# Folding head 0's probability sum and the first gate row's partial sum to 64 partitions in an AdaLN transformer block

## What was changed

The fold starts with head 0 instead of head 1 (`FOLD_FROM`), so that `fold`, `upper_half` and the side by side halves hold for head 0's sum too. The partial sum of the first gate row stays in its bank; ScalarE copies its upper 64 partitions, VectorE adds them, ScalarE makes the high half behind the exponentials of head 0, and VectorE the low half behind that of head 1's keys. Its matmul with the ones has one pass.

```diff
-FOLD_FROM = 1
+FOLD_FROM = 0
...
-        upper = prob[0:F, 0, :]
+        upper, ga_upper = prob[0:F, 0, :], prob[0:F, 1, :]
...
+            def ga_upper_half():
+
+                act.wait_ge(s_part, KT * (ROW_GA + 1))
+                act.activation(ga_upper, ps[BANK_SUM][F:P, :], ACT.Copy).then_inc(s_gaupper, 1)
+
+            def ga_hi():
+                act.wait_ge(s_gafold, 1)
+                act.activation(part_hl[0:F, HI, :], ps[BANK_SUM][0:F, :], ACT.Copy).then_inc(s_parthi, 1)
...
             wqk_hi(1)
-            part_hi(0)
+            ga_upper_half()
             wv_hi(1)
...
                 exps(u)
                 if u == 0:
+                    ga_hi()
                     wqk_hi(2)
...
-                if PART_OF.get(u) in (ROW_GA, ROW_GB):
+                if PART_OF.get(u) == ROW_GB:
...
-                    dve.scalar_tensor_tensor(total if j < KT - 1 else part, row_in[r][:, j, :], by(j), total,
+                    dve.scalar_tensor_tensor(total if j < KT - 1 or r == ROW_GA else part, row_in[r][:, j, :], by(j), total,
...
+            def ga_fold():
+
+                dve.wait_ge(s_gaupper, 1)
+                dve.tensor_tensor(ps[BANK_SUM][0:F, :], ps[BANK_SUM][0:F, :], ga_upper, ALU.add).then_inc(s_gafold, 1)
+
+            def ga_lo():
+                dve.wait_ge(s_parthi, 1)
+                dve.tensor_tensor(part_hl[F:P, HI, :], ps[BANK_SUM][0:F, :], as_f32(part_hl[0:F, HI, :]),
+                                  ALU.subtract).then_inc(s_partlo, 1)
...
-                if ends in (ROW_GA, ROW_GB):
+                if ends == ROW_GA:
+                    ga_fold()
+                if ends == ROW_GB:
                     part_lo((ROW_GA, ROW_GB).index(ends))
...
                     k_lo(u + 1)
                 else:
                     sum_last()
+                if ends == ROW_GA:
+                    ga_lo()
                 if folds(u):
                     fold(u)
...
-                    for p in (LO, HI):
-                        ins = pe.matmul(ps[BANK_SUM][:, :], ones_r[:, :], part_hl[:, p, :], start=p == LO, stop=p == HI)
+                    passes = (HI,) if r == ROW_GA else (LO, HI)
+                    for p in passes:
+                        ins = pe.matmul(ps[BANK_SUM][:, :], ones_r[:, :], part_hl[:, p, :], start=p == passes[0], stop=p == HI)
```

More of the change, by code:

```diff
@@ L169, in adaln_block @@
         s_colpart, s_cols, s_mod1 = sem("s_colpart"), sem("s_cols"), sem("s_mod1")
+        s_gaupper, s_gafold = sem("s_gaupper"), sem("s_gafold")
         s_part, s_parthi, s_partlo, s_row, s_guard, s_rowdone = (sem("s_part"), sem("s_parthi"), sem("s_partlo"),
```

## What the kernel has to compute

```python
mod = (_silu(L0_c) @ L0_wmod).reshape(L0_c.shape[0], 6, 1, -1)
sa, ca, ga, sb, cb, gb = (mod[:, 0], mod[:, 1], mod[:, 2], mod[:, 3], mod[:, 4], mod[:, 5])
ga = (2 * (ga >= 0) - 1) * jnp.maximum(jnp.abs(ga), 0.25)
gb = (2 * (gb >= 0) - 1) * jnp.maximum(jnp.abs(gb), 0.25)
h = _layernorm(x, axis=-1) * (1 + ca) + sa
x = x + ga * _L0_attn_ref(h, L0_attn_w_qkv, L0_attn_w_o)
h = _layernorm(x, axis=-1) * (1 + cb) + sb
x = x + gb * _L0_ffn_ref(h, L0_ffn_wq_gate, L0_ffn_s_gate, L0_ffn_wq_up, L0_ffn_s_up, L0_ffn_wq_down, L0_ffn_s_down)
```

```python
scores = jnp.einsum('bhqd,bhkd->bhqk', q, k) / jnp.sqrt(jnp.float32(D_HEAD))
probs = jax.nn.softmax(scores, axis=-1)
values = jnp.einsum('bhqk,bhkd->bhkd', probs, v)
```

## Where the time went without the edit

| | before |
| --- | --- |
| median of 3 runs | 311.25 us (310.88 to 311.53) |
| the profiled execution: time | 311.19 us |
| its span, slowest core (all cores) | 309.3 us (307.7 to 309.3) |
| TensorE busy | 302.1 us, 98% |
| VectorE (DVE) busy | 225.9 us, 73% |
| ScalarE (ACT) busy | 186.8 us, 60% |
| GpSimd (POOL) busy | 127.7 us, 41% |
| granted TensorE clock, all cores | 0.998 to 1.000 |
| chain of waits, share by engine | TensorE 77%, issue 18%, DMA 2% |

### Profiler output for the unedited kernel

The page is one execution under the profiler, slowest core; times in us unless marked ns, Lnnn a source line. Parts: engine busy times, 40 slices in busy tenths (PEclk is TensorE's granted clock), DMA queues, the critical chain, the costliest instruction groups (busy, mean ns, idle before and its releaser), DMA issues.

```text
span 309.3 us, 4240 instructions; the slowest of 8 cores (307.7 to 309.3 us)
## 1 busy us (share of the span) xinstructions
PE 302.1 (98%) x1442; PEld 253.6 (82%) x1442; DVE 225.9 (73%) x406; ACT 186.8 (60%) x357; POOL 127.7 (41%) x112
## 2 busy tenths in 40 slices
PE   7899999999999999999999999999999999999994
PEld 7788888888888888888878888888887999888883
DVE  2888888878788877969888867759787958333335
ACT  5468468767768686765586695855782437353210
POOL 1153845889564555637275645553610210000000
PEclk9999999999999999999999999999999999999999
DMA  7992992266542961555243341300410009500003
GB/s 184 299 327 66 243 259 90 62 210 186 183 150 70 284 220 67 176 210 192 80 155 110 132 162 46 136 0 0 141 64 0 3 0 291 220 1 2 0 0 140
DMA packets 12727, 39.90 MB, mean 129 GB/s; under 512 B 1824, under 2 KB 2080, under 8 KB 12192
## 3 DMA queue, kind: packets, MB, share of 16 engines
q1 hardware_dynamic: 12272, 39.21, 40.9%
q10 hardware_dynamic: 432, 0.40, 0.4%
HBM read 38.55 MB, written 1.05 MB: 128 GB/s over the span
## 4 chain that ended last, share of the span: by engine, by line
PE 77%; issue 18%; DMA 2%; DVE 1%; ACT 1%; POOL 0%; POOLq 0%; SPq 0%
PE bank L1023 71%; DMA res<-x 2%; PE bank L1039 1%; PE bank L1154 1%; PE bank L1101 1%; PE bank L1250 1%; PE bank L1163 0%; ACT hF L549 0%; PE bank L1150 0%; PE bank L1104 0%; PE bank L1129 0%; POOL hT_hl L412 0%; ACT prob L586 0%; PE bank L1134 0%; POOLq L80 0%
## 5 line engine op out<-in xcount | busy, mean ns | idle before, releaser
L1023 PE MATMUL bank<-hT_hl,w_hl 128*128 128x512 f32 (+1 forms) x676 | 153.1, 382 | 0.0
L1023 PEld LDWEIGHTS bank<-hT_hl,w_hl 128*128 128x128 f32 x676 | 123.4, 188 | 24.8 <-issue 0.4
L380 POOL TENSOR_TENSOR w_hl<-wqkv_raw,w_hl 128x512 fp32r<-128x512 f32 x48 | 61.7, 1298 | 32.4 <-ACT w_hl L471 28.7
L1023 PE MATMUL bank<-wo_hl,v_hl 128*128 128x512 f32 x208 | 50.5, 390 | 0.0
L502 ACT ACTIVATE bank<-bank,neg_max 128x512 f32<-128x512 f32 x62 | 40.7, 657 | 11.4 <-DVE neg_max L716 11.4
L1023 PE MATMUL bank<-k_hl,q_hl 128*128 128x512 f32 x192 | 46.1, 389 | 0.0
L1023 PEld LDWEIGHTS bank<-wo_hl,v_hl 128*128 128x128 f32 x208 | 38.9, 188 | 8.0
L716 DVE TENSOR_REDUCE neg_max<-bank 128x1 f32<-128x512 f32 x64 | 42.0, 687 | 0.8 <-PE bank L1023 0.7
L1023 PEld LDWEIGHTS bank<-k_hl,q_hl 128*128 128x128 f32 x192 | 36.0, 188 | 7.5
L401 POOL TENSOR_TENSOR wo_hl<-wo_raw,wo_hl 128x512 fp32r<-128x512 f32 x16 | 20.6, 1296 | 30.2 <-ACT wo_hl L485 30.2
L406 POOL TENSOR_TENSOR v_hl<-v_sum,v_hl 128x512 fp32r<-128x512 f32 x15 | 19.4, 1296 | 25.1 <-ACT v_hl L532 24.9
(11 more groups left out here) (140 smaller groups left out, 388.3 us busy)
## 6 DMA issues: line engine op xcount, KB each, us to landing
w_int<-wffn SPq DMA_DIRECT2D x15, 768.0 KB, 5.8
wqkv_raw<-wqkv SPq DMA_DIRECT2D x15, 512.0 KB, 5.6
wqkv_raw<-wqkv SPq DMA_DIRECT2D x18, 256.0 KB, 3.5
wo_raw<-wo SPq DMA_DIRECT2D x16, 256.0 KB, 3.5
wqkv_raw<-wffn SPq DMA_DIRECT2D x3, 768.0 KB, 5.3
w_int<-wmod_cols SPq DMA_DIRECT2D x4, 512.0 KB, 9.7
hF<-wmod_rows SPq DMA_DIRECT2D x4, 512.0 KB, 9.2
res<-x SPq DMA_DIRECT2D x4, 256.0 KB, 5.4
```

The source lines that it names most:

```text
L380: return pool.tensor_tensor(w_hl[:, h % 2, LO, cols], wqkv_raw[:, h % 2, a, :, :].rearrange("p k n -> p (k n)"), as_f32(w_hl[:, h % 2, HI, ...
L1023: ins = pe.matmul(out_, lhsT_hl(left), rhs_hl(right), start=start and n == 0, stop=stop and n == len(passes) - 1)
```

## Forecast, written ahead of the run

TensorE was taken to bound the kernel where the change acts. To 311.25 us came 2.05 of delay at head 1's values, making 313.3, less 0.1 for overlapping delays: 313.2 us predicted, range 311.8 to 314.2.

## Measured

Slower: a run takes 0.67% more time than it did.

With the change the kernel took 313.17 us (median of 4 runs, 312.86 to 313.31), the kernel before 311.14 us on the same chip (4 runs, 310.88 to 311.53). The ratio is 1.0067, with a 95% interval of 1.0054 to 1.0080: the change made the kernel 2.03 us slower.

The account below looks back on a forecast made before the run.

Parts of the forecast that it names:

- TensorE bounds this stage and gives nothing back later: From 24 to 57 us TensorE is busy without a gap, so it has no idle time to recover a delay.
- TensorE waits 0.85 us for the gate row's low half: Gate row's matmul: TensorE ready at 35.36 us, low half done on VectorE only at 36.2, a stall of 0.85.
- The gate operations end 2.25 us late, and head 1's maxima start as late: VectorE behind head 0's fold: gate operations end at 39.7 instead of 37.43 us, so head 1's maxima start 2.25 late.
- Head 0's sum starts 1.2 us late on TensorE: Matmul of head 0's sums waits for its operands, 1.2 us later than 38.53; its spared pass leaves 0.95.
- The values of head 1 wait for the low half of head 2's queries: Head 1's value products need the bank freed by that subtraction at 45.75 us; they start 2.05 late instead of at 43.7.
- its 2.05: Delay in us of head 1's value products on TensorE, added to 311.25 to give 313.3.
- From head 3 on no further stall: By head 3 VectorE has slack again, so no further TensorE stall is expected.
- Each pass saved is worth 0.23 us: Gate row's and head 0's sums each lose a TensorE pass: 0.23 us each, 0.46 together, if operands come in time.
- 0.1 us taken off for delays that overlap: Taken off the sum of 313.3 us for overlapping delays, giving 313.2.

## Afterwards

### Why the prediction was right

The forecast was 313.2 us; 313.17 was measured. That it is so near is in part luck: it started from 311.25 us, where the kernel before then had 311.14, and added 1.95, where 2.03 was measured. The main cause of the slowdown is the place of VectorE's operations in head 0's unit. The change put three operations in a row ahead of head 1's maxima: the low half of the folded gate row, the fold of head 0's sum, and, with a crossing to ScalarE and back, that sum's low half, which GpSimd had made before; the two gate operations were left waiting behind them. VectorE came 2.20 us late to head 1's maxima, and the lag went through the low half of head 2's queries to TensorE, which needs that bank for the values of head 1. Head 2's scores began 2.16 us late and head 15's 2.17, and the time rose by 2.03.

That it is VectorE's lag, and not TensorE's stalls added up, was shown by three kernels in which TensorE waited for the low half of head 2's queries, each with another lag. Head 0's sum folded alone: lag at head 1's maxima 1.50 us, head 2's scores 1.45 late, time 1.65 over the kernel before. Both folded, with the gate row's low half ahead of the second term of head 0's sum: 1.54, 1.50, 1.63. That, and the gate operations ahead of the sum's low half: 0.79, 0.74, 0.99. The last two do the same work as the change, in another order, so the work by itself doesn't set the time. Whether the shift of 0.74 us that the last one keeps is the work of VectorE's three added operations, or still their order, stays open. The gate row folded alone gave 0.86, 0.89 and 0.80, but by another way: TensorE was late by its own stall at the gate row and did not wait for the queries. Times and shifts differ by up to 0.25 us; the intervals of the times are about 0.4 to either side, and the start of the kernel, which varies from core to core, is not in the shifts.

Step by step:

- **TensorE bounds this stage and gives nothing back later.** Right. The shift of 2.16 us at head 2's scores was 2.17 at head 15's, thirteen heads later.
- **TensorE waits 0.85 us for the gate row's low half.** Right in kind, and a little small. The profile shows 0.77 us idle, and the matmul began 0.94 us later after head 0's scores than before. With the gate row folded alone this stall cost 0.80 us; with it removed and the rest of the change kept, the time was still 1.63 us over the kernel before. So it was real, and not the larger part.
- **The gate operations end 2.25 us late, and head 1's maxima start as late.** Right: 2.20 us in the median over the cores.
- **Head 0's sum starts 1.2 us late on TensorE.** Right: 13.94 us after 12.71, 1.23.
- **The values of head 1 wait for the low half of head 2's queries.** Right: 0.78 us idle there. The times from the start of head 0's scores show the slack. In the kernel before the queries' low half ended at 17.66 us and the values began at 20.68 - 2.75 = 17.93, 0.27 later; with the change they began 0.14 after it (44.85 to 44.99 us on the slowest core), the least between these two in any of the kernels. So only 0.13 us was to spare, and the lag passed almost whole into the time: 2.20 - 0.13 = 2.07 at the values. The rest of the 2.16 comes from the first product behind the wait, which took 0.47 us in the profile instead of 0.39. The forecast left out both the 0.14 and this, and so its 2.05 fell short.
- **From head 3 on no further stall.** Right: the distance from head 2's scores to head 15's was the same in both kernels (194.00 - 20.68 = 173.32 us, and 196.17 - 22.84 = 173.33).
- **Each pass saved is worth 0.23 us.** Mis-sized where TensorE had to wait. From the gate row's matmul to head 1's scores went 0.46 us with two passes and 0.33 with one, a gain of 0.13. With the gate row's low half moved ahead in VectorE's queue, so that TensorE did not wait, it was 0.26, a gain of 0.20. The matmul behind a wait took 0.50 us in the profile instead of 0.39.
- **0.1 us taken off for delays that overlap.** Not borne out: the trace has 2.16 us of shift where the sum had 2.05. The measured difference of the medians, 2.03, happened to lie at the lower of the two; with an interval of 0.0054 to 0.0080 of 311.14 us, 1.7 to 2.5, it doesn't tell them apart.

The durations of VectorE carried the forecast, because they hardly vary: its additions and subtractions over 512 elements took 0.68 to 0.69 us, on 64 partitions as on 128, so that folding to 64 spares VectorE nothing. The Trainium skill, in VectorE: DVE Perf Modes, under the TRN2 errata on SBUF-source operations, states (N + 151)/0.96 ns for an fp32 `tensor_tensor` add, 691 ns at N = 512, and the trace agrees.

TensorE's busy time does not show this loss: 302.1 us with and without the change, while the time rose by 2.03. The Trainium skill, in Perfetto Trace Analysis, under Identifying the Most-Contended Engine, warns that TensorE's matmul busy share is no good measure of how close a kernel is to its roofline, the bound set by the engine's peak rate, since its instructions are pipelined; the trace agrees that they are, with records of 0.39 us that follow each other every 0.23.

### What to carry to other kernels

A change that spares the bounding engine a pass must be costed on the queue of the engine that makes the operand: write down what stands ahead of it and what stands behind, and follow the last of these to the next place where the bounding engine waits. There the slack counts (here 0.13 us against a lag of 2.2), not the sum of the stalls. Where two chains must share an in-order engine, put the operation that is ready first, and fill the time in which another engine works on the longer chain: the same operations in two other orders took 1.63 and 0.99 us over the kernel before, instead of 2.03. None of the orders that were tried brought the time back to that of the kernel before.

### What the runs showed of the hardware

- The idle time that the profile shows ahead of a matmul is less than the delay that it brings. At the gate row 0.77 us idle went with a start 0.94 us later. Matmuls that follow each other start every 0.23 us, while each record lasts 0.39, so that 0.16 of the wait lies under the last record; 0.77 + 0.16 = 0.93.
- A matmul right behind a wait has a longer record: 0.50 us for the gate row and 0.47 for head 0's sum, where the same matmuls without a wait took 0.39. Both take from what a spared pass gives. What makes them longer was not tried.
